# Layer four attention: score maxima in a ring of three PSUM banks instead of two

## The diff under test

The maxima, and the turned shifts, go round three banks, 4, 5 and 7, instead of 4 and 5. The token rows of units 0 to 5 take their places in the same ring (`maxima_keys3` lists the order in which PE makes them); those of units 6 and 7 stay in bank 7, now as a group "K" of their own. The values' sums are alone in group "V" with bank 6. Since `plan` dealt the old group's keys to 6 and 7 in turn, they had bank 6 before as well. Token rows are signalled by their group's own semaphore, and the attention starts with no wait for the former contents of banks 4 to 7 as a whole: each first fill has its own wait. No arithmetic changes.

```diff
@@ -451,7 +451,7 @@
         shift_ready = {l: sig(f"{l}_shift_ready") for l in ("l1x", "l3x")}
         shift_in = {"l1x": sig("l1x_shift_in", 32)}
         shift_in3 = [sig(f"l3x_shift_in{b}", 64) for b in range(2)]
-        v_ready, tok_ready = sig("l3x_v_ready"), sig("l3x_tok_ready")
+        v_ready = sig("l3x_v_ready")
         pv_done = {"l1x": sig("l1x_pv_done", NH1 // 4, 2), "l3x": sig("l3x_pv_done", KV3 // 2, 2)}
         xq_ready, y_ready = sig("xq_ready"), sig("y_ready", T)
         yq_ready = sig("yq_ready", T)
@@ -640,9 +640,35 @@
         plan("l2r", 1, **tiles2_keys([3], [4], [6], [7]))
         plan("l3h", 0, M=([2, 5], 1, [key for w in range(2) for key in max_keys([w])]),
              S=([0], 1, [("col", n, part) for n in range(2) for part in range(PARTS)]))
-        plan("l3x", 0, M=([4, 5], 1, max_keys(range(2, UNITS))),
+        def maxima_steps3():
+
+            due = []
+            for w in range(2, UNITS):
+                for k in range(16):
+                    yield due + [("max", w, k)]
+                    due = [("shT", w - 1)] if k == SHIFT_AT and w > 2 else []
+            for _ in range(4):
+                yield []
+            yield [("shT", UNITS - 1)]
+
+        def maxima_keys3():
+
+            stream, made = maxima_steps3(), []
+            for g in range(8 * UNITS):
+                made += next(stream, []) + next(stream, [])
+                w, m = g // 8, g % 8
+                if m == 4 and 0 < w <= ON_POOL:
+                    made.append(("tok", w - 1))
+            return made
+
+        def turned_rows3(w):
+
+            return pl["l3x"]["M"] if w < ON_POOL else pl["l3x"]["K"]
+
+        plan("l3x", 0, M=([4, 5, 7], 1, maxima_keys3()),
              S=([0, 2], 2, [key for w in range(UNITS) for key in score_keys(w)]),
-             V=([6, 7], 1, [(name, w) for w in range(UNITS) for name in ("pv", "tok")]))
+             V=([6], 1, [("pv", w) for w in range(UNITS)]),
+             K=([7], 1, [("tok", w) for w in range(ON_POOL, UNITS)]))
         def blocks3(n):
 
             return range(SC3 - 1 + n % 2)
@@ -813,7 +839,7 @@
             shift_in_place(range(1))
             results_in(1)
             shift_in_place(range(1, UNITS))
-            f = pl["l3x"]["V"]
+            f = turned_rows3(3)
             sp.wait_ge(f.drained(0, ("tok", 3)), f.read(0, ("tok", 3)))
             for c in range(DC):
                 load(q3d(we_gu, DC, E, 2 * H_R3)[:, c], We_gate_up.rearrange("e (c p) h -> c p e h", p=P)[c], "l3e")
@@ -1745,15 +1771,15 @@
 
             def tokens3(w):
 
-                f, p = pl["l3x"]["V"], w // 4
-                pe.wait_ge(f.drained(0, ("pv", w)), f.read(0, ("pv", w)))
+                f, fv, p = turned_rows3(w), pl["l3x"]["V"], w // 4
+                pe.wait_ge(fv.drained(0, ("pv", w)), fv.read(0, ("pv", w)))
                 pe.wait_ge(f.drained(0, ("tok", w)), f.empty(0, ("tok", w)))
                 v = f.slot(0, ("tok", w))
                 for t in range(T):
                     for a in range(2):
                         last = pe.transpose(v[:, (2 * t + a) * P:(2 * t + a + 1) * P],
                                             oT3[p][w % 2][:, a * S + t * P:a * S + (t + 1) * P], ident)
-                last.then_inc(tok_ready.sem, 1)
+                last.then_inc(f.filled, 1)
 
             def attention3_head(beside):
 
@@ -1777,18 +1803,17 @@
                     yield
 
             def maxima3():
-                for w in range(2, UNITS):
-                    for k in range(16):
-                        max3(w, k)
-                        yield
-                        if k == SHIFT_AT and w > 2:
-                            shift3(w - 1)
-                yield from steps(4)
-                shift3(UNITS - 1)
+                for step in maxima_steps3():
+                    for name, *at in step:
+                        if name == "max":
+                            max3(*at)
+                        else:
+                            shift3(*at)
+                    yield
 
             def attention3():
 
-                banks_free("l3x", 0)
+                banks_free("l3x", 0, besides=(4, 5, 6, 7))
                 maxima = maxima3()
                 for g in range(8 * UNITS):
                     w, m = g // 8, g % 8
@@ -2260,8 +2285,8 @@
                 act.copy(oT3[w // 4][w % 2], f.slot(0, ("pv", w))).then_inc(f.drained(0, ("pv", w)), 1)
 
             def tokens_moved3(w):
-                f = pl["l3x"]["V"]
-                act.wait_ge(tok_ready.sem, tok_ready.count(w))
+                f = turned_rows3(w)
+                act.wait_ge(f.filled, f.full(0, ("tok", w)))
                 if w >= 2:
                     act.wait_ge(x3_ready.sem, x3_ready.count(w - 2))
                 act.copy(tok_rows[w % 2], f.slot(0, ("tok", w))).then_inc(f.drained(0, ("tok", w)), 1)
@@ -3180,11 +3205,11 @@
 
             def results3(w):
 
-                f, n, b, p = pl["l3x"]["V"], w // 2, w % 2, w // 4
+                f, n, b, p = turned_rows3(w), w // 2, w % 2, w // 4
                 v = f.slot(0, ("tok", w)).rearrange("p (t g n k) -> p t n g k", t=T, g=G3, k=HALF)
                 r = rec3[w % 2].rearrange("p (t n g) -> p t n g", t=T, g=G3)
                 o = q3d(res3[p], T, D)[:, :, b * P:(b + 1) * P]
-                dve.wait_ge(tok_ready.sem, tok_ready.count(w))
+                dve.wait_ge(f.filled, f.full(0, ("tok", w)))
                 dve.wait_ge(x3_ready.sem, x3_ready.count(w - 2))
                 for t in range(T):
                     dve.reciprocal(r[:, t], v[:, t, :, :, HD3])
```

## What the kernel has to compute

```python
def _L3_xattn_ref(q, k, v):           # q: layernorm(x) (4,256,256); k, v: from ctx (4,256,64)
    b, s, _ = q.shape                 # QH = 32 query heads, KVH = 8, G = 4, D = 8
    qh = q.reshape(b, s, KVH, G, D).transpose(0, 2, 3, 1, 4)
    kh = k.reshape(b, s, KVH, D).transpose(0, 2, 1, 3)
    vh = v.reshape(b, s, KVH, D).transpose(0, 2, 1, 3)
    scale = 1.0 / jnp.sqrt(jnp.float32(D))
    scores = jnp.einsum('bkgsd,bktd->bkgst', qh, kh) * scale
    attn = jax.nn.softmax(scores, axis=-1)
    out = jnp.einsum('bkgst,bktd->bkgsd', attn, vh)
    return out.transpose(0, 3, 1, 2, 4).reshape(b, s, E)
```

## Where the time went without the edit

| | |
|---|---|
| median of 3 runs | 818.59 us (817.67 to 820.45) |
| profiled execution | span 816.7 us |
| PE busy | 707.3 us (87%) |
| DVE busy | 539.1 us (66%) |
| ACT busy | 353.9 us (43%) |
| POOL busy | 214.8 us (26%) |

### Its profile

How to read it: one execution, slowest core, us unless ns; L and a number is a source line. 1 busy time by engine, 2 the same in 40 slices (tenths; PEclk the granted TensorE clock), 3 DMA queues, 4 the chain that set the end, 5 groups by cost and what they waited for, 6 DMA issues and landing times. The chain is left out here.

```text
span 816.7 us, 14003 instructions
## 1 busy us (share of the span) xinstructions
PE 707.3 (87%) x4479; PEld 467.5 (57%) x4485; DVE 539.1 (66%) x1627; ACT 353.9 (43%) x622; POOL 214.8 (26%) x307
## 2 busy tenths in 40 slices
PE   9999997988987785798868988986888899999995
PEld 4644466666764674576746767652233227776773
DVE  5786898788773879678861571657876756423554
ACT  2663455455445664221124314334488693212220
POOL 0002595002000132013313550632252220242340
PEclk9999999999998999789998999997599999999998
DMA  6994421040000310000160150011000043032315
GB/s 197 342 218 102 145 75 46 4 156 1 3 2 0 104 53 1 1 1 26 40 214 33 54 192 14 34 40 66 2 2 2 3 150 65 33 110 79 105 61 171
DMA packets 55566, 60.24 MB, mean 74 GB/s; under 512 B 13847, under 2 KB 48808, under 8 KB 55496
## 3 DMA queue, kind: packets, MB, share of 16 engines
q1 hardware_dynamic: 50408, 46.02, 19.6%
q0 software_dynamic: 4848, 13.28, 4.7%
q10 hardware_dynamic: 240, 0.05, 0.0%
HBM read 34.92 MB, written 24.20 MB: 72 GB/s over the span
## 5 line engine op out<-in xcount | busy, mean ns | idle before, releaser
L1928 ACT ACTIVATE arenas<-psum 128x512 f32<-128x512 f32 (+6 forms) x89 | 63.2, 732 | 60.3 <-PE psum L1134 51.6
L3156 DVE TENSOR_REDUCE arenas<-psum 128x2 f32<-128x512 f32 x96 | 62.0, 685 | 19.6 <-PE psum L1706 18.5
L943 POOL TENSOR_SCALAR arenas<-arenas,small 128x1024 f32<-128x1024 f32 x8 | 9.0, 1128 | 161.2 <-DVE small L2895 161.2
L960 POOL DMA_INDIRECT experts_l<-shared,small x30 | 29.1, 969 | 81.4 <-ACT shared L2228 72.8
L1123 PE MATMUL psum<-conb 128*128 128x512 bf16 x167 | 44.6, 413 | 4.9 <-ACT early L1928 3.1
L1134 PE MATMUL psum<-conb,shared 128*128 128x128 bf16 (+2 forms) x512 | 39.2, 231 | 10.3 <-issue 5.7
L1134 PE MATMUL psum<-con,early 128*128 128x128 f32 (+1 forms) x188 | 33.3, 287 | 15.5 <-ACT late L1928 4.4
L1134 PEld LDWEIGHTS psum<-conb,shared 128*128 128x128 bf16 (+2 forms) x512 | 34.0, 118 | 17.8 <-issue 14.9
L3121 DVE TENSOR_TENSOR shared<-shared,psum 128x128 f32<-128x128 f32 x30 | 8.6, 287 | 53.3 <-PE psum L1659 26.6
L1928 ACT ACTIVATE late<-psum 128x512 f32<-128x512 f32 (+1 forms) x51 | 25.6, 501 | 40.3 <-PE psum L1134 40.3
L2275 ACT ACTIVATE early<-psum 128x1024 f32<-128x1024 f32 x32 | 32.4, 1037 | 22.3 <-PE psum L1723 22.0
(11 more groups left out here) (436 smaller groups left out, 1792.2 us busy)
## 6 DMA issues: line engine op xcount, KB each, us to landing
sorted_l<-late SPq DMA_DIRECT2D x3, 1920.0 KB, 16.7
early<-sorted_l SPq DMA_DIRECT2D x6, 645.0 KB, 5.7
early<-in_L_ffn_sw SPq DMA_DIRECT2D x3, 1024.0 KB, 9.2
late<-sorted_l SPq DMA_DIRECT2D x23, 129.0 KB, 2.1
sorted_l<-late SPq DMA_DIRECT2D x1, 2944.0 KB, 23.5
early<-in_L_ffn_We_gate_up SPq DMA_DIRECT2D x2, 1408.0 KB
early<-in_L_ffn_expert_w SPq DMA_DIRECT2D x2, 1024.0 KB, 6.6
early<-in_L_ffn_w SPq DMA_DIRECT2D x1, 2048.0 KB, 8.2
```

Source lines behind the costliest of these rows:

```text
L960: pool.indirect_dma_start(expert_rows2[p], bass.IndirectOffsetOnAxis(dest2[p][:, i:i + 1], 0), out_r2[k], None).then_inc(outs_sent[k], 16)
L1928: act.activation(dst, view(v), ACT.Copy, scale=scale).then_inc(f.drained(i, key), 1)
L3156: dve.tensor_reduce(nm, q3d(f.slot(0, ("max", w, k)), 2, S), X, ALU.max, negate=True)\
```

## A guess before measuring

The prediction took PE and DVE stopping each other through two maxima banks as the bound. Gains of 4.6 + 0.3 + 1.0 less 0.5 made 5.4 us, giving 813.2 us, range 809.0 to 817.0.

## On the chip

New time over old: 0.9858, so faster.

The changed kernel takes 807.19 us (805.30 to 809.73, 4 runs) against 819.31 us (817.67 to 820.45, 4 runs) of the kernel before on the same chip: ratio 0.9858, interval 0.9823 to 0.9893. The profiled execution spans 804.3 us, 12.4 us less than the 816.7 us of before. PE is busy 700.3 us (87%), DVE 538.4 us, ACT 352.6 us, POOL 214.5 us.

The account below looks back on a forecast made before the run.

Parts of the forecast that it names:

- the two engines block each other through two banks: In the maxima beat PE and DVE, neither full, stop each other: 9.3 us of PE waits and 16.8 us of DVE's.
- The new beat: Two score tiles and four maxima: from 3.09 to about 2.7 us, PE's own estimated work, still above DVE's 2.49.
- units 2 to 5: Units 2, 4 and 5, four beats each, gain 12 x 0.38 = 4.6 us; unit 3 gains 0.3 us.
- Units 0 and 1: At half clock with PE busy 13.67 of 15 us, little waiting is left to remove: 1.0 us gained.
- The shorter first wait: At the attention's start, earlier first scores bring nothing of their own, since DVE waits there for the routed results.
- Unit 3: ACT also copies turned columns there and is nearly full, so only 0.3 us is gained.
- The token rows' price in the ring: Token rows wait for a late ACT copy and may hold the third fill: 0.1 us in five units, 0.5 us back.
- the case against: Token rows hold a ring bank about 1.5 us in each of six units, giving 822 us; slower by over 0.3%: 0.05.
- Units 6 and 7 bound by ACT: The last two units have no maxima and stay bound by ACT, busy 14.89 of 16 us.
- All of it on the path to the end: The whole 5.4 us counts towards the end time, because PE runs on without a gap after the attention.

## Afterwards

### Why the prediction was right in direction and too small by more than half

The main cause is the third bank for the maxima. With two, TensorE (PE) and VectorE (DVE) stop each other in every beat of four maxima tiles (two score tiles, four maxima tiles and one set of values); with three, DVE reduces without pause, and its own 2.49 us set the beat instead of 3.09. The median went from 819.31 to 807.19 us, ratio 0.9858 (0.9823 to 0.9893); of the 12.4 us between the profiled executions, 11.05 lie in the attention. With three banks only from unit 4's maxima on, 7.2 us of these 11.05 came (9.0 by the medians); with three banks only for the maxima of units 2 and 3, which are made beside units 0 and 1, 4.4 us came (3.3 by the medians); with the shorter first wait alone, nothing (ratio 0.9995, 0.9969 to 1.0021). The first two add up to 11.6 us, 0.6 more than the whole. Where two banks are left, the times of the kernel before come back, though all the rest of the change is in: 34.86 us against 34.92 up to unit 0's token rows with three banks only from unit 4's maxima on, 15.46, 14.52 and 13.46 us against 15.47, 14.50 and 13.46 from unit 1's token rows to unit 4's with three only for the maxima of units 2 and 3. So the other parts of the change bring nothing.

- **Forecast 813.2 us, range 809.0 to 817.0; measured 807.19.** Faster was right. The gain was given as 5.4 us and was 12.1 by the medians, 12.4 between the profiled executions.
- **That the two engines block each other through two banks** was right. From unit 0's token rows to unit 4's, all but all of it at full clock, PE's listed waits for a maxima bank went from 8.7 to 0.3 us and DVE's for a filled one from 16.2 to 8.5.
- **The new beat, put at about 2.7 us as PE's own work, is the first step that failed.** It was taken as 3.09 less PE's 9.3 us of waits over some 20 beats. By that sum itself it is 0.47 us a beat and 2.6 us. But the trace models the ends of pipelined matmuls, and PE's waits are counted from those ends, so the list leaves waits out: in one beat of the changed kernel some 0.25 us, between a score matmul at 635.81 us and the maxima matmul at 636.28. PE's own work is thus below the new beat of 2.49 us (values at 634.11 and 636.60 us). The floor is DVE: four reductions of 128x512, 0.62 us from start to start, and its 0.6 us of pause in each beat was the better measure of the gain. Between the token rows of units 3 and 4, four beats, 13.46 us became 11.18. For units 2 to 5 the forecast had 4.9 us less 0.5; with the third bank from unit 4's maxima on alone, which is beside units 2 to 5, the attention lost 7.2.
- **Units 0 and 1, put at 1.0 us because PE was busy 13.67 of 15 us there, is the second step that failed, and for its size it missed by more.** With the third bank for their maxima alone the attention lost 4.4 us. The row said that PE was busy; at half clock (granted clock 0.50) that does not mean that DVE, which shares the banks, was. From the last copy of turned columns to unit 0's token rows PE was busy 28.2 of 34.92 us and DVE 26.45; after the change DVE's idle time there was 5.2 instead of 8.5 us. At half clock a maxima matmul lasts 0.40 us instead of 0.27, so a refill takes longer, and a bank handed back late presumably costs more.
- **The clock's earlier return was not in the forecast's sum.** Of the profiles without added matmuls, the three with two banks for these maxima have 34.1, 34.1 and 37.5 us at half clock around the attention's start, the three with three banks 20.5, 20.5 and 17.1. By the Trainium skill, "TensorE: Matmul & The Clock Gate", in "A second HAM failure mode: psum-queue depth-cycling", a kernel that cycled through PSUM banks left its matmul engine idle for short moments between groups of matmuls, often enough that the clock swung between its two levels. The runs here agree in that short waits of PE went ahead of a fall: with two banks and matmuls added to keep PE busy, the clock fell at 575.5 us after waits for DVE of 0.47, 1.27 and 0.32 us. They differ in that the two-bank kernels without added matmuls did not swing but stayed at half clock in one piece. Why a third bank shortens it is not shown.
- **How much of the 4.4 us is the clock** stays open. With two banks and the added matmuls, half clock fell to 10.2 us and the stretch to unit 0's token rows from 34.92 to 32.84 us: 2.1 us. With three banks and the same matmuls it was 30.56 us, 2.3 us less again. The added matmuls' own cost is in both, so with two banks that much more clock is worth 2.1 us and whatever they cost; the third bank is worth 2.3 us with little half clock in either kernel (10.2 and 6.8 us).
- **The shorter first wait, said to bring nothing of its own**, was right: putting it back left 806.18 us and the stretches unchanged to 0.05 us.
- **Unit 3, nearly full on ScalarE (ACT), put at 0.3 us,** fits: from unit 1's token rows to unit 3's, 29.97 us became 27.29, and less 2.28 us for the halves of units 2 and 4 in it that leaves 0.4 us, an estimate.
- **The token rows' price in the ring, put at 0.5 us**, was more as waits between unit 0's token rows and unit 4's: 1.9 us of PE for ACT's copy of them and 1.7 us of their transposes for a bank. What it cost in time no run shows alone. It was not the 1.5 us in each unit of the case against, 822 us, since full units got shorter by 1.1 to 2.28 us with it included.
- **Units 6 and 7 bound by ACT**, right: the stretch from unit 4's token rows to unit 7's lost only 0.63 us, at its front, where unit 5 still has maxima. **All of it on the path to the end** fits: from unit 7's token rows to the end it was 139.7 us before and 138.9 after, so nothing was given back there.

### What to carry to other kernels

When a producer and a consumer both idle in each beat and name each other as what they waited for, compare the beat with the larger of the two engines' own work taken from start-to-start distances (here DVE's 4 x 0.62 us against a beat of 3.09), not from beat less waits: of an engine whose instruction ends are modelled, the waits come out too small. A bank borrowed from a use that needs it only once in four beats can end the blocking even though that use then waits in the ring. And where TensorE's granted clock is at half beside such waits, a high busy share is no sign that nothing can be gained: price the stretch whole, by the other engine's busy time.

### What the runs showed of the hardware that was not expected

- The length of the half-clock time followed the number of banks for the maxima beside units 0 and 1: 34.1, 34.1 and 37.5 us with two, 20.5, 20.5 and 17.1 with three, in one profile of each kernel. The mean granted clock of all runs agrees: medians of 0.943 to 0.944 with two, 0.951 to 0.953 with three. The early return in the changed kernel was not chance.
- A full clock alone was worth little at the attention's start: with two banks and 24 matmuls added to keep PE busy, 24 us less of half clock shortened the attention by 1.9 us (118.57 to 116.66), the added matmuls' cost included. Between the token rows of units 0 and 1 it went with more: 3.4 us more of half clock with 1.14 us (17.05 instead of 15.91; two banks, the shorter first wait alone), and 6.8 us more with 1.50 us (16.30 instead of 14.80; three banks, the added matmuls).
- DVE's reduction of 128x512 f32 out of PSUM lasts 0.69 us alone, but seven of them in a row took 4.38 us, 0.62 us each; with three banks this is the floor of the beat. By the Trainium skill, "VectorE: DVE Perf Modes", section "The perf-mode tier table (the rule you actually need)", this operation has one mode only, 1x, wherever its data lie. In the traces here it ran at one speed, with a mean of 685 ns before and 684 ns after the change over 96 reductions.
